# Graph attention: the mask turned by DMA transposes and added by TensorE with the identity as the stationary operand, on tiles of 128 rows

## The chip, the cores and the metric

The kernel runs on one core of one Trainium2 chip. The metric is the device time in microseconds (us), lower is better. Engines are called TensorE (PE in the profile; PEld is its weight loads), VectorE (DVE), ScalarE (ACT), GpSimd (POOL) and SyncE (SP, which only issues DMAs here).

## What is computed

Eight graphs of N = 1500 nodes with 64 features each, an adjacency matrix of 1500 x 1500 zeros and ones per graph (about 0.5% ones), four heads of 16 features. Everything is float32 in the reference:

```python
feats = einsum('bnf,hfo->bhno', h, kernel)
f_self = einsum('bnf,hfd->hbnd', h, attention_kernel)
f_other = einsum('bnf,hfd->hbdn', h, attention_kernel_2)
scores = einsum('hbnd,hbdm->hbnm', f_self, f_other)
masked = a_h * scores
masked = where(masked >= 0, masked, 0.2 * masked) / sqrt(16)
masked = masked + where(a_h == 0, -1e9, 0)
attn = softmax(masked, axis=-1) * where(a_h == 0, 0, 1)
y = relu(einsum('bhnm,bhmo->bhno', attn, feats) + bias)
x = layernorm(x + y)
```

## The kernel before

Nodes lie in 12 tiles of 125 rows (TILE, TILES). A chunk is four tiles of query nodes n (CT, CHUNK = 500); a graph has three chunks (CPG), the run 24 (CHUNKS, counted by k; c = k % 3 is the chunk's place in its graph). For a chunk the kernel goes over all 12 tiles mt of neighbour nodes m, in two steps u each (a pair of heads per step), so a chunk has 24 steps (STEPS) and the run 576. Scores are held transposed: neighbours m on the partitions, queries n along the free dimension.

A step on TensorE (L664 to L684) fills one of two score buffers in PSUM, two banks each. For each half j of the chunk it adds the mask and the product of keys and queries in the same accumulation. The mask is (adjacency - 1) x 1e30 in bf16, held with queries n on the partitions. It gets into the transposed scores by a matmul that has a block of the mask as the stationary operand and two identities side by side (eye_pair) as the moving one, 250 columns, two of them per half (L674). Keys and queries are stacks of 108 rows (three bf16 parts of each value, and 12 rows for the shift of the softmax), 250 columns per head, two heads per half (L680). ScalarE then writes Prelu of the scores from PSUM to exps in SBUF (L423), one call per step, and takes the exponential of a pair of steps one pair later (L403). TensorE multiplies them with the values, three pairs later (attend, L647, float32), in one PSUM bank per chunk (attended).

The shift of the softmax is minus the row maximum of the masked raw scores of each query. For the chunk ahead TensorE computes raw scores again with queries on the partitions (raw_scores, L622): a wide product of two banks and a narrow one of one bank for each of the 16 pairs of tile and head, in the tensor turn. VectorE adds the mask and reduces them (L462, L471; L449 for chunk 0). These products, the projections of the next graph (x_t, q_k, values) and the finish of the chunk before stand in slots, three per mt, by a table of uses that is worked out ahead (L137 to L181). Maxima of chunk k are computed from slot 25 of chunk k-2 to slot 25 of chunk k-1. The first four of a graph each wait for the key and query stacks of one head to land.

GpSimd builds the mask, four tiles per chunk, two chunks ahead (L292); it also makes the shift parts, adds the residual, normalizes, and splits the projections of the next graph (L297, L299). SP's queue issues, in order: in the second chunk of a graph the 48 DMAs of the next graph's stacks (load_stacks, L201 and L203); then four loads of adjacency rows of chunk k+3, each in two parts of 112 and 13 rows; the residual; x two graphs ahead; the store of chunk k-1; and the shift rows of chunk k+1 (L218).

Of the kernel before, what the change touches and what calls it, by code (L numbers as in the profile page):

```python
# [5 lines left out]
def graph_attention_resnorm(nc: bass.Bass, x: bass.AP, adj: bass.AP, w_value: bass.AP, w_self: bass.AP,  # L6
# [6 lines left out]
    TILE = 125  # L13
    TILES = N // TILE
# [4 lines left out]
    HALF = CHUNK // 2  # L19
# [8 lines left out]
    LAG = 3  # L28
    SLOTS = 3 * TILES

    ctx = ExitStack()
    with ctx:
# [7 lines left out]
        eye_pair = sb("eye_pair", [TILE, 2, TILE], BF16)  # L40
# [6 lines left out]
        adj_in = sb("adj_in", [TILE, CT, N])  # L47
# [3 lines left out]
        mask = sb("mask", [TILE, CPG, CT, N], BF16)  # L51
# [5 lines left out]
        part1 = sb("part1", [128, N], BF16)  # L57
        part2 = sb("part2", [128, N], BF16)
        part3 = sb("part3", [128, N], BF16)
        rest = sb("rest", [128, N])  # L60
# [9 lines left out]

        exps = sb("exps", [TILE, EXPS, 2, 2, HALF])

# [10 lines left out]
        scores = ctx.enter_context(nc.psum_tensor("scores", [TILE, 2, 2, 512], F32))  # L83
        turn = ctx.enter_context(nc.psum_tensor("turn", [128, 3, 512], F32))
        attended = ctx.enter_context(nc.psum_tensor("attended", [128, 512], F32))

        scores_banks = scores[:, :, :, :].rearrange("m s j n -> m (s j) n")
# [3 lines left out]
        adj_landed = [sem(f"adj_landed{t}") for t in range(CT)]  # L91
# [13 lines left out]
        mask_ready = sem("mask_ready")  # L105
        part1_ready = sem("part1_ready")
# [22 lines left out]
        def in_pairs(of, a):  # L129
            return of[:, a * N // 2:(a + 1) * N // 2].rearrange("p (q b n) -> p b q n", q=PAIRS, b=2)  # L130
# [59 lines left out]
        def load_rows(eng, dst, src, landed):  # L190

            eng.dma_start(dst[0:112], src[0:112]).then_inc(landed, 16)
            eng.dma_start(dst[112:TILE], src[112:TILE]).then_inc(landed, 16)

        def load_stacks(eng, g, heads):
            parts = (part1, part2, part3)
            order = ((0, 0), (0, 1), (0, 2), (1, 0), (1, 1), (2, 0))
            for h in heads:
                for n, (pq, pk) in enumerate(order):
                    rows = slice(n * D, (n + 1) * D)  # L200
                    eng.dma_start(q_stack[rows, g % 2, h, :], parts[pq][h * D:(h + 1) * D, :]  # L201
                                  ).then_inc(stacks_landed[h], 16)
                    eng.dma_start(k_stack[rows, g % 2, h, :], parts[pk][64 + h * D:64 + (h + 1) * D, :]  # L203
                                  ).then_inc(stacks_landed[h], 16)

        @block.sync
        def _(sp):
            def load_x(g):
                load_rows(sp, x_in, x[g].rearrange("(t p) f -> p t f", p=TILE), x_landed)

            def load_adj(k, t):
                rows = k % CPG * CHUNK + t * TILE
                load_rows(sp, adj_in[:, t, :], adj[k // CPG, rows:rows + TILE, :], adj_landed[t])

            def load_shifts(k):
                sp.wait_ge(narrow_read, use_no["shifts", k])
                n0 = k % CPG * CHUNK
                sp.dma_start(q_stack[PARTS:ROWS, par(k), :, n0:n0 + CHUNK],  # L218
                             shift_rows[PARTS:ROWS, :].rearrange("r (a n) -> r a n", a=1).to_broadcast(
                                 [3 * HEADS, HEADS, CHUNK])).then_inc(shifts_landed, 16)  # L220

            def load_residual(k):
                if k > 0:

                    sp.wait_ge(hidden_ready, k)
                rows = k % CPG * CHUNK
                sp.dma_start(residual[:, :, :], x[k // CPG, rows:rows + CHUNK, :].rearrange(
                    "(t p) f -> p t f", p=TILE)).then_inc(residual_landed, 16)

            def store_chunk(k):  # L230
                sp.wait_ge(normed_ready, k + 1)
                rows = k % CPG * CHUNK
                sp.dma_start(out[k // CPG, rows:rows + CHUNK, :].rearrange("(t p) f -> p t f", p=TILE),
                             normed[:, :, :]).then_inc(out_landed, 16)

            load_x(0)
# [7 lines left out]
            load_stacks(sp, 0, (0, 2))  # L244
            for k in (1, 2):
# [471 lines left out]
```

## Time and profile before

| | before |
|---|---|
| time, median of 3 runs | 1272.72 us (1269.45 to 1276.02) |
| profiled execution | 1272.92 us, span 1271.2 us |
| TensorE, matmuls | 1165.7 us busy (92%), 8560 instructions |
| TensorE, weight loads | 727.2 us (57%) |
| ScalarE | 1079.8 us (85%) |
| VectorE | 800.9 us (63%) |
| GpSimd | 349.0 us (27%) |
| granted TensorE clock, mean | 0.992 |
| DMA queue of SP | 64216 packets, 99.69 MB, 34.0% of 16 engines |

The page of the profile gives busy time per engine; TensorE's matmuls overlap in their records, so its share overstates how full the array is. Other views group instructions by line, sum up who waited for whom, list instructions in order of time, follow the chain of work that ended last, and give busy time by stretch. The merged rows of a timeline show the start of the first of a run of equal instructions and the time from there to the end of the last; the distance between two starts on TensorE is what a matmul costs in a stream. A line number is that of the kernel before.

### The profile page before, as it was taken

The numbers are of one execution on the slowest core, as the hardware profiler recorded it, in microseconds if no ns is written. First come the engines' busy times: TensorE is split into PE (matmuls) and PEld (weight loads), VectorE is DVE, ScalarE is ACT, GpSimd is POOL, SyncE is SP. The second block draws the span as 40 slices with busy tenths as digits, with TensorE's granted clock in tenths as the row PEclk, the third lists the DMA queues.
The fourth block names the chain that finished last, engine by engine and source line by source line (L and its number), as shares of the span: only waits on it lengthen the run. The fifth ranks groups of instructions, "written<-read, shape, count | busy, mean of one in ns | idle before, by whom it ended". The sixth has DMA issues, their size and how long they took to land.

```text
span 1271.2 us, 21838 instructions
## 1 busy us (share of the span) xinstructions
PE 1165.7 (92%) x8560; PEld 727.2 (57%) x8560; DVE 800.9 (63%) x1879; ACT 1079.8 (85%) x907; POOL 349.0 (27%) x482
## 2 busy tenths in 40 slices
PE   2768999999999999999999999999999999999984
PEld 1244666656665566656666566665666566666652
DVE  4846666766766666756767667666667567667500
ACT  1047799988999899998999899998999889999995
POOL 2041322232223422333322422233223323221211
PEclk9999999999999999999999999999999999999997
DMA  8680353314604264313534255042533036200000
GB/s 161 128 194 16 69 125 88 97 36 106 153 11 112 47 137 100 78 44 67 142 75 98 42 118 135 11 112 52 132 100 89 22 73 155 56 7 7 11 9 4
DMA packets 66848, 102.35 MB, mean 81 GB/s; under 512 B 47450, under 2 KB 48602, under 8 KB 66746
## 3 DMA queue, kind: packets, MB, share of 16 engines
q1 hardware_dynamic: 64216, 99.69, 34.0%
q10 hardware_dynamic: 2530, 1.28, 0.8%
q8 instruction: 67, 1.10, 0.4%
q14 instruction: 35, 0.29, 0.1%
HBM read 78.27 MB, written 3.07 MB: 64 GB/s over the span
## 4 chain that ended last, share of the span: by engine, by line
PE 75%; DVE 13%; ACT 6%; issue 3%; DMA 1%; POOL 1%; SPq 1%; ACTq 0%; DVEq 0%; POOLq 0%
PE turn L622 21%; PE scores L674 17%; PE attended L647 17%; PE scores L680 16%; DVE masked_out L462 7%; ACT exps L423 3%; ACT exps L403 2%; DVE masked_out L449 2%; DVE rest L498 1%; PE turn L582 1%; PE turn L616 1%; DVE masked_out L471 1%; ACT part L391 1%; PE turn L590 1%; DMA k_stack<-part 1%
## 5 line engine op out<-in xcount | busy, mean ns | idle before, releaser
L423 ACT ACTIVATE exps<-scores 125x1000 f32<-125x1000 f32 x576 | 572.6, 1013 | 161.0 <-PE scores L680 154.2
L462 DVE CUSTOM_DVE_ANT_0 masked_out<-turn,mask 125x1000 bf16<-125x1000 f32 x368 | 441.0, 1198 | 245.5 <-PE turn L622 238.3
L403 ACT ACTIVATE exps<-exps 125x2000 f32<-125x2000 f32 x288 | 540.8, 1879 | 0.0
L674 PE MATMUL scores<-eye_pair,mask 125*125 125x250 bf16 x2304 | 445.2, 275 | 10.9 <-ACT exps L423 7.3
L680 PE MATMUL scores<-q_stack,k_stack 108*125 108x250 bf16 x2304 | 437.8, 271 | 0.0
L622 PE MATMUL turn<-k_stack,q_stack 96*125 96x500 bf16 x1128 | 373.4, 396 | 47.2 <-DMA k_stack<-part 15.3
L674 PEld LDWEIGHTS scores<-eye_pair,mask 125*125 125x125 bf16 x2304 | 289.5, 136 | 124.6 <-issue 38.3
L647 PE MATMUL attended<-exps,values 125*32 125x500 f32 x2304 | 303.5, 598 | 2.6 <-ACT exps L403 2.6
L680 PEld LDWEIGHTS scores<-q_stack,k_stack 108*125 108x125 bf16 x2304 | 283.7, 138 | 0.0
L622 PEld LDWEIGHTS turn<-k_stack,q_stack 96*125 96x125 bf16 x1128 | 133.3, 137 | 260.4 <-DVE halves L462 109.7
L471 DVE CUSTOM_DVE_ANT_0 masked_out<-turn,mask 125x500 bf16<-125x500 f32 x368 | 248.1, 674 | 50.9 <-PE turn L622 45.8
L292 POOL TENSOR_SCALAR mask<-adj_in 125x1500 bf16<-125x1500 f32 x96 | 138.5, 1443 | 223.4 <-PE scores L680 195.2
L328 POOL TENSOR_TENSOR hidden<-hidden,bias_row 125x256 f32<-125x256 f32 x24 | 17.6, 732 | 331.4 <-DVE hidden L512 331.4
L647 PEld LDWEIGHTS attended<-exps,values 125*32 125x32 f32 x2304 | 45.6, 108 | 88.6 <-issue 78.7
L341 POOL TENSOR_SCALAR var_eps<-moments 125x4 f32<-125x4 f32 x24 | 4.8, 201 | 196.5 <-DVE moments L525 196.5
L348 POOL TENSOR_SCALAR normed<-hidden,moments,rstd 125x64 f32<-125x64 f32 x96 | 54.6, 583 | 2.7
L498 DVE TENSOR_TENSOR rest<-turn,part 128x375 f32<-128x375 f32 x32 | 16.1, 544 | 53.6 <-ACT part L391 53.6
L493 DVE COPY sums<-attended 128x500 f32<-128x500 f32 x24 | 16.2, 675 | 49.8 <-PE attended L647 49.8
L309 POOL TENSOR_SCALAR clipped<-top 125x16 f32<-125x16 f32 x24 | 4.8, 201 | 131.4 <-DVE top L482 90.5
L471 DVE DVE_READ_ACCUMULATOR2_ANT halves<- 125x1 f32 x368 | 30.6, 83 | 0.0
L462 DVE DVE_READ_ACCUMULATOR2_ANT halves<- 125x1 f32 x368 | 30.6, 83 | 0.0
L489 DVE CAST shift_rows<-turn 12x500 bf16<-12x500 f32 x24 | 16.4, 684 | 17.7 <-PE turn L611 17.7
(54 smaller groups left out, 365.9 us busy)
## 6 DMA issues: line engine op xcount, KB each, us to landing
adj_in<-in_adj_dram SPq DMA_DIRECT2D x96, 656.2 KB
q_stack<-part SPq DMA_DIRECT2D x180, 46.9 KB, 2.1
k_stack<-part SPq DMA_DIRECT2D x180, 46.9 KB, 2.1
adj_in<-in_adj_dram SPq DMA_DIRECT2D x96, 76.2 KB
residual<-in_x_dram SPq DMA_DIRECT2D x24, 125.0 KB
out_dram<-normed SPq DMA_DIRECT2D x24, 125.0 KB
x_in<-in_x_dram SPq DMA_DIRECT2D x8, 336.0 KB
q_stack<-shift_rows SPq DMA_DIRECT2D x24, 46.9 KB
```

What stands on the lines that cost most here:

```text
L292: gp.tensor_scalar(mask[:, k % CPG, t, :], adj_in[:, t, :], -1.0, MASKED, ALU.add, ALU.mult).then_inc(mask_ready, 1)
L348: last = gp.tensor_scalar(normed[:, t, :], hidden[:, t, :], moments[:, t, 0:1], rstd[:, t:t + 1], ALU.subtract, ALU.mult)
L403: act.activation(both, both, ACT.Exp, scale=SCALE).then_inc(probs_ready, 1)
L423: act.activation(exps[:, g % EXPS].rearrange("p j h n -> p j (h n)"), scores[:, g % 2, :, 0:CHUNK], ACT.Prelu, alpha=SLOPE).then_inc(leaky ...
L449: ve.tensor_tensor_reduce(out=masked_out[:, e % 2, :].rearrange("p (a m) -> p a m", a=CPG), in0=banks[0:TILE, 0:CPG, 0:CHUNK], in1=mask[:, ...
L462: ve.tensor_tensor_reduce(out=masked_out[:, 0, 0:2 * CHUNK].rearrange("p (a m) -> p a m", a=2), in0=wide[0:TILE, :, 0:CHUNK], in1=mask[:, ...
L471: ve.tensor_tensor_reduce(out=masked_out[:, 1, 0:CHUNK], in0=narrow[0:TILE, 0:CHUNK], in1=mask[:, k % CPG, t, 2 * CHUNK:N], scale=1.0, sca ...
L498: last = ve.tensor_tensor(in_pairs(rest, a)[:, odd], pairs_in_turn[:, odd], in_pairs(part1, a)[:, odd], ALU.subtract)
L622: return pe.matmul(into, q_stack[0:PARTS, par(k), h, n0:n0 + TILE], k_stack[0:PARTS, par(k), h, a * CHUNK:(a + 1) * CHUNK], start=True, st ...
L647: last = pe.matmul(attended[32 * h:32 * h + 32, 0:CHUNK], values[:, par(k), mt, h, :], exps[:, g % EXPS, :, h % 2, :], start=mt == 0, stop ...
L674: pe.matmul(scores[:, g % 2, j, 0:CHUNK].rearrange("m (h n) -> m h n", h=2)[:, :, s * TILE:(s + 1) * TILE], mask[:, c, 2 * j + s, m], eye_ ...
L680: last = pe.matmul(scores[:, g % 2, j, hp * HALF:(hp + 1) * HALF], k_stack[:, p, h, m], q_stack[:, p, h, n0:n0 + HALF], start=False, stop= ...
```

## The change

Tiles get 128 rows; the last tile of a graph has 92 (LAST). A chunk is 512 queries wide, the third of a graph 476 (width). The buffers that are transposed or multiplied as whole tiles are padded to 1536 (PADDED) and cleared at the start by VectorE.

The mask keeps its form (queries on the partitions), in two buffers instead of three. SP turns each of its tiles by a DMA transpose into mask_t, which has neighbours on the partitions. A step then has four matmuls in place of eight: per head, one that adds mask_t with the identity as stationary operand, and one of keys and queries, each 512 columns wide. The score buffers, exps and row maxima get 512 columns per bank in place of 500. A branch in which GpSimd adds the mask is there too, but the list of its steps (POOL_STEPS) is empty.

On SP's queue the transposes of chunk k+1 come at the start of chunk k, once the scores of chunk k-1 are done. Of the next graph's stacks head 0 goes ahead of them; heads 1 to 3 go between the loads of adjacency rows. The shift rows now go ahead of the store. Adjacency rows, x, residual and output move as 128 partitions, with an extra DMA for the last tile (80 and 12 rows for adjacency, 92 for the others). GpSimd makes its masks without waiting for the scores, behind waits for transposes and maxima, and goes through a list of places in the chunk (MASK_AT and so on). VectorE's statistics move from slot 18 to 29.

```diff
-    TILE = 125
-    TILES = N // TILE
+    TILE = 128
+    TILES = -(-N // TILE)
...
-        mask = sb("mask", [TILE, CPG, CT, N], BF16)
+        mask = sb("mask", [TILE, 2, CT, PADDED], BF16)
+        mask_t = sb("mask_t", [TILE, 2, TILES, CHUNK], BF16)
...
+            def turn_mask(k, t):
+                sp.wait_ge(mask_ready, CT * k + t + 1)
+                sp.dma_start(mask_t[:, k % 2, :, t * TILE:(t + 1) * TILE], mask[:, k % 2, t, :], transpose=True
+                             ).then_inc(mask_turned[k % 2], 16)
...
+            sp.wait_ge(padded, 1)
             load_x(0)
...
             load_stacks(sp, 0, (0, 2))
+            for t in range(CT):
+                turn_mask(0, t)
...
             for k in range(CHUNKS):
                 c, g = k % CPG, k // CPG
-                if c == 1 and g + 1 < GRAPHS:
+                stacks = c == 1 and g + 1 < GRAPHS
+                if stacks:
                     sp.wait_ge(part3_ready, g + 3)
-                    load_stacks(sp, g + 1, range(HEADS))
-                if k + 3 < CHUNKS:
+                    load_stacks(sp, g + 1, (0,))
+                if k + 1 < CHUNKS:
+                    if k > 0:
+
+                        sp.wait_ge(scores_full, STEPS * k)
                     for t in range(CT):
+                        turn_mask(k + 1, t)
+                for t in range(CT):
+                    if stacks and t + 1 < HEADS:
+                        load_stacks(sp, g + 1, (t + 1,))
+                    if k + 3 < CHUNKS:
                         sp.wait_ge(mask_ready, CT * (k + 2) + t + 1)
                         load_adj(k + 3, t)
                 load_residual(k)
                 if c == 0 and 2 <= g + 2 < GRAPHS:
                     sp.wait_ge(wide_full, use_no["x_t", g + 1])
                     load_x(g + 2)
+                if k + 1 < CHUNKS:
+                    load_shifts(k + 1)
                 if k > 0:
                     store_chunk(k - 1)
-                if k + 1 < CHUNKS:
-                    load_shifts(k + 1)
...
+                if k >= 2:
+
+                    gp.wait_ge(mask_turned[k % 2], 16 * CT * (k // 2))
+                    gp.wait_ge(top_ready, k - 1)
...
+            ve.memset(x_in[64:TILE, TILES - 1, :], 0.0).then_inc(padded, 1)
+            ve.memset(top[:, :, :, :], 0.0).then_inc(padded, 1)
+            ve.memset(mask[:, :, :, :], 0.0).then_inc(padded, 1)
+            ve.memset(halves[:, :, :, :, :], 0.0).then_inc(consts_ve, 1)
             ve.memset(values[:, :, :, :, :], 0.0).then_inc(consts_ve, 1)
...
-                pe.wait_ge(mask_ready, CT * (k + 1))
+                pe.wait_ge(mask_turned[k % 2], 16 * CT * (k // 2 + 1))
                 pe.wait_ge(shifts_landed, 16 * (k + 1))
...
                     for j in range(2):
-                        for s in range(2):
-                            pe.matmul(scores[:, g % 2, j, 0:CHUNK].rearrange("m (h n) -> m h n", h=2)[
-                                          :, :, s * TILE:(s + 1) * TILE],
-                                      mask[:, c, 2 * j + s, m], eye_pair[:, :, :], start=s == 0, stop=False,
-                                      skip_group_check=True)
-                        for hp in range(2):
-                            h, n0 = 2 * pair + hp, c * CHUNK + j * HALF
-                            last = pe.matmul(scores[:, g % 2, j, hp * HALF:(hp + 1) * HALF], k_stack[:, p, h, m],
-                                             q_stack[:, p, h, n0:n0 + HALF], start=False, stop=True,
-                                             skip_group_check=True)
+                        h = 2 * pair + j
+                        into = scores[0:rows, g % 2, j, 0:n]
+                        if u not in POOL_STEPS:
+                            pe.matmul(into, eye_b[0:rows, 0:rows], mask_t[0:rows, k % 2, mt, 0:n],
+                                      start=True, stop=False, skip_group_check=True)
+                        last = pe.matmul(into, k_stack[:, p, h, m0:m0 + rows], q_stack[:, p, h, n0:n0 + n],
+                                         start=u in POOL_STEPS, stop=True, skip_group_check=True)
                     last.then_inc(scores_full, 1)
```

## Rows read from the trace of the kernel before

**Rows 1.** The page, part 1: engine, busy us, share of the span, instructions.

```profile
PE 1165.7 (92%) x8560; PEld 727.2 (57%) x8560; DVE 800.9 (63%) x1879; ACT 1079.8 (85%) x907; POOL 349.0 (27%) x482
```

**Rows 2.** Busy us by stretch (instructions), granted clock, DMA share, GB/s.

```profile
71.00:138.00 67.00, 57.67 (x344) 34.31 (x344) 39.86 (x87) 43.62 (x38) 15.00 (x16) 0.95 0.46 107
582.00:631.00 49.00, 48.08 (x372) 30.69 (x371) 33.50 (x82) 44.30 (x39) 12.56 (x20) 1.00 0.46 106
1166.00:1209.00 43.00, 42.01 (x333) 27.21 (x329) 23.30 (x58) 42.20 (x36) 7.39 (x15) 1.00 0.04 8
```

**Rows 3.** Waits: engine, line, releaser, us in total, times, longest us.

```profile
ACT exps L423 <- PE scores L680: 154.2, 171, 52.0
```

**Rows 4.** Timeline of ScalarE near the end: start us, us, what.

```profile
1151.20 1.89 ACT L423 ACTIVATE exps<-scores 125x1000 f32<-125x1000 f32 x2
1152.97 1.88 ACT L403 ACTIVATE exps<-exps 125x2000 f32<-125x2000 f32 x1
1154.73 1.01 ACT L423 ACTIVATE exps<-scores 125x1000 f32<-125x1000 f32 x1
```

**Rows 5.** Timeline of TensorE in the middle of the run: start us, us, what.

```profile
619.07 0.38 PE L674 MATMUL scores<-eye_pair,mask 125*125 125x250 bf16 x2
...
619.94 0.38 PE L622 MATMUL turn<-k_stack,q_stack 96*125 96x500 bf16 x1
...
622.03 1.05 PE L647 MATMUL attended<-exps,values 125*32 125x500 f32 x8
623.00 0.42 PE L622 MATMUL turn<-k_stack,q_stack 96*125 96x500 bf16 x1
...
624.13 0.59 PE L622 MATMUL turn<-k_stack,q_stack 96*125 96x500 bf16 x2
```

**Rows 6.** Chain of work that ended last, 600 to 640 us: start, us, what.

```profile
611.74 0.43 PE turn L622 x2
```

**Rows 7.** Timeline of SP's queue around a graph's stacks: start us, us, what.

```profile
573.55 0.59 SPq L201 DMA_DIRECT2D q_stack<-part  x1
...
605.67 0.59 SPq L203 DMA_DIRECT2D k_stack<-part  x1
...
607.37 0.34 SPq L192 DMA_DIRECT2D adj_in<-in_adj_dram  x1
```

**Rows 8.** Timeline of POOL, same place.

```profile
579.77 6.01 POOL L292 TENSOR_SCALAR mask<-adj_in 125x1500 bf16<-125x1500 f32 x4 [6.32 <-PE scores L680]
```

**Rows 9.** DMA issues: what, queue, count, KB each, median us to landing.

```profile
q_stack<-part SPq DMA_DIRECT2D x180, 46.9 KB, 2.1
```

**Rows 10.** Timeline of SP's queue: first and last x load before 100 us.

```profile
0.79 0.39 SPq L192 DMA_DIRECT2D x_in<-in_x_dram  x1
...
91.43 5.46 SPq L193 DMA_DIRECT2D x_in<-in_x_dram  x1
```

**Rows 11.** Busy us by stretch, as rows 2, at the start.

```profile
0.00:8.00 8.00, 0.04 (x1) 0.05 (x1) 6.32 (x5) 1.28 (x1) 1.73 (x12) 1.00 0.36 64
...
22.00:36.00 14.00, 0.39 (x1) 0.29 (x2) 0.00 (x0) 0.00 (x0) 1.44 (x1) 1.00 1.12 144
```

**Rows 12.** Timeline of VectorE at the start: start us, us, what.

```profile
1.50 2.62 DVE L435 MEMSET values<- 125x3072 f32 x1 [1.50 <-PEq L706]
...
4.34 0.11 DVE L438 MEMSET shift_parts<- 125x64 uint32 x1
4.49 6.48 DVE L441 COPY k_stack<-own_head 12x6000 bf16<-12x6000 bf16 x2
12.92 1.00 DVE L498 TENSOR_TENSOR rest<-turn,part 128x375 f32<-128x375 f32 x2 [1.95 <-ACT part L391]
```

**Rows 13.** Timeline of TensorE at the start, with the wait before in brackets.

```profile
35.61 0.65 PE L622 MATMUL turn<-k_stack,q_stack 96*125 96x500 bf16 x1 [15.31 <-DMA k_stack<-part]
```

**Rows 14.** Groups of instructions: weight loads; busy us, mean ns, idle before.

```profile
L674 PEld LDWEIGHTS scores<-eye_pair,mask 125*125 125x125 bf16 x2304 | 289.5, 136 | 124.6 <-issue 38.3 <-ACT exps L423 35.3
...
L611 PEld LDWEIGHTS turn<-eye_pair,shift_parts 125*32 125x32 bf16 x96 | 5.4, 97 | 18.2 <-DVE halves L471 9.5 <-issue 8.8
```

More of the change, by code:

```diff
@@ L105, in graph_attention_resnorm @@
         mask_ready = sem("mask_ready")
+        mask_turned = [sem(f"mask_turned{p}") for p in range(2)]
+        mask_added = sem("mask_added")
         part1_ready = sem("part1_ready")
@@ L188, in par, with width, rows_of, adj_loads @@
             return (k // CPG) % 2
-        def load_rows(eng, dst, src, landed):
-            eng.dma_start(dst[0:112], src[0:112]).then_inc(landed, 16)
-            eng.dma_start(dst[112:TILE], src[112:TILE]).then_inc(landed, 16)
+        def width(k):
+            return CHUNK if k % CPG < CPG - 1 else N - (CPG - 1) * CHUNK
+        def rows_of(tile):
+            return TILE if tile < TILES - 1 else LAST
+        def adj_loads(k, t):
+            n = CT * k + t
+            return sum(1 + (at % TILES == TILES - 1) for at in range(n % ADJS, n + 1, ADJS))
+        def chunk_loads(k):
+            return k + 1 + (k + 1) // CPG
+        def pool_adds(k, u):
+            return len(POOL_STEPS) * k + sum(at <= u for at in POOL_STEPS)
         def load_stacks(eng, g, heads):
@@ L620, in raw_scores @@
             def raw_scores(k, t, h, a, into):
-                n0 = (k % CPG) * CHUNK + t * TILE
-                return pe.matmul(into, q_stack[0:PARTS, par(k), h, n0:n0 + TILE],
-                                 k_stack[0:PARTS, par(k), h, a * CHUNK:(a + 1) * CHUNK], start=True, stop=True)
+                n0, rows, m0 = (k % CPG) * CHUNK + t * TILE, rows_of(k % CPG * CT + t), a * CHUNK
+                return pe.matmul(into[0:rows, 0:width(a)], q_stack[0:PARTS, par(k), h, n0:n0 + rows],
+                                 k_stack[0:PARTS, par(k), h, m0:m0 + width(a)], start=True, stop=True)
             def early_top(e):
@@ L646, in attend @@
                     g = STEPS * k + 2 * mt + h // 2
-                    last = pe.matmul(attended[32 * h:32 * h + 32, 0:CHUNK], values[:, par(k), mt, h, :],
-                                     exps[:, g % EXPS, :, h % 2, :], start=mt == 0, stop=mt == TILES - 1,
+                    last = pe.matmul(attended[32 * h:32 * h + 32, 0:width(k)], values[m, par(k), mt, h, :],
+                                     exps[m, g % EXPS, h % 2, 0:width(k)], start=mt == 0, stop=mt == TILES - 1,
                                      skip_group_check=True)
```

192 lines of the change are left out of this document (111 added, 81 removed).

## The prediction

> **What bounds the kernel now.** I read the shares of busy time first: TensorE is at 92%, ScalarE at 85%, VectorE at 63% [rows 1]. Matmuls overlap in their records, so 92% alone does not make TensorE the bound. The busy times by stretch say more. In a chunk from the middle (582 to 631 us) TensorE is busy for 48.08 of 49 us, ScalarE for 44.30, VectorE for 33.50 and the DMA engines for 0.46 of the time; near the end (1166 to 1209 us), where few row maxima are left to compute, a chunk takes 43 us and ScalarE is busy for 42.20 of it; in the first chunk (71 to 138 us), into which the maxima of two chunks fall, TensorE is busy for 57.67 of 67 us only, since its products for the maxima wait for VectorE to read the ones before [rows 2]. The waits agree: ScalarE waited 154.2 us for scores of TensorE, of which 52 us are the start [rows 3]. So in 21 of 24 chunks TensorE's order of work sets the pace; the first is held by the row maxima, the last two (few maxima left) by ScalarE.
>
> How far TensorE's time can fall before ScalarE takes over is read from ScalarE's timeline at a place where it does not wait: two Prelus start 1.77 us before the exponential, and the exponential 1.76 us before the next Prelu [rows 4]. That is 3.53 us for a pair of steps, 42.4 us for the 12 pairs of a chunk and about 43.5 with the copies, against 49 now [rows 2]. The floor is 5 us per chunk away, so whatever TensorE saves should reach the end, in those 21 chunks.
>
> **TensorE, scores.** Before, a step is eight matmuls of 250 columns: four put the mask in, four multiply keys by queries. After, it is two of the one and two of the other, with 512 columns (476 in the third chunk of a graph). The columns stay: 8 x 250 = 2000 before, and 4 x (512 + 512 + 476)/3 = 2000 on average after. Only what a matmul costs beside its columns can go. The timeline shows one step from 619.07 to 619.94, 0.87 us for the eight [rows 5]. At the granted clock of 1.0 (the 2.4 GHz level in [rows 2]) 250 columns are 104.2 ns, so each has 0.87/8 - 0.1042 = 4.6 ns on top. The chain of work that ended last has two matmuls of 500 columns in 0.43 us [rows 6], which is 208.3 + 6.7 each. Four of them are then 0.85 to 0.86 us in place of 0.87. I take 18 ns per step (four fixed parts of 4.6 ns less). 504 steps (21 chunks of 24) x 18 ns = 9.1 us off. Bounds: nothing, if the fixed part grows with the width as the 6.7 ns suggest, and 15 us if a matmul of 512 columns has no more on top than the best rows here.
>
> The halved number of weight loads (from eight to four a step) brings nothing by itself: they lie under the matmuls, as 0.109 us per matmul of 104.2 ns of columns shows [rows 5]. Row maxima, value products, Prelu and exponential keep their sums of columns: 1500 per pass before and after. Chunks one and two of a graph get 2.4% longer and the third 4.8% shorter, which cancels. The last, ScalarE-bound chunk of the run is a third one (2 us shorter), the one before it is a second one (1 us longer): I count 0 to -1 us and leave it out.
>
> **The DMA transposes.** Each chunk gets four, of 128 x 1536 bf16, 393 KB each. The mask of chunk k+1 is turned when chunk k begins and is wanted 48 us later, so their own time is hidden. What they cost lies on SP's queue, which is in order, and it matters where a graph's key and query stacks are issued. Before, the 48 stack DMAs go out from 573.55 to 606.3, 0.68 us apart on average [rows 7]. After, head 0's twelve go out first (they end at 581.7), then four transposes (their wait for the scores of the chunk before is over by 579.8, when POOL passes the same wait [rows 8]), and then heads 1, 2 and 3 with a mask row load (0.34 us) between them. With X for SP's time per transpose, head 3's last stack is issued at 581.7 + 4X + 36 x 0.68 + 3 x 0.34 = 607.2 + 4X, and it lands 2.1 us later, at 609.3 + 4X [rows 9]. TensorE wants it for the row maximum that runs at 624.13 [rows 5]. So X may be up to (624.1 - 609.3)/4 = 3.7 us before anything waits. Queued behind that wait on TensorE is everything, scores first, and ScalarE behind them.
>
> No transpose is in this trace, so X is bounded by rows: 0.34 us for a plain load [rows 7], and 5.46 us for the second x load, issued into a queue that is full [rows 10]. The nearest is the load of x, which is also made of 256-byte pieces (1500 of them against 1536); into an empty queue its first part is issued in 0.39 us [rows 10]. I take 1 to 3 us, below the limit, and 0 us in the sum. The transfers: during the first 8 us, where x and the weights are all that moves, the DMA engines are busy for 0.36 x 8 = 2.9 us [rows 11]. At 3 us each, four transposes are 12 us per chunk beside 0.46 of 49 us (23 us) [rows 2], which fits.
>
> **The start.** VectorE gets a fill of the mask buffer in front: 128 x 12288 bf16. The fill of the values (3072 f32) takes 2.62 us, and a bf16 buffer of 128 elements is filled as 64 words [rows 12]. So it is 6144 words, 5.2 us, or 10.5 us if it went by elements. VectorE is free at 10.97 now and is wanted at 12.92 [rows 12]: 5.2 + 0.4 (small fills) - 1.95 = 3.7 us late, 9 at the worst. The cover for it: the first row maximum waits until 35.61 for a stack to land [rows 13], with the DMA engines full from 22 to 36 us (share 1.12) [rows 11], so part of the delay is taken up by a queue that drains meanwhile. I take 2 us, with 0 to 9 as bounds.
>
> **Sum.** The profiled execution has 1272.92 us, a span of 1271.2 and 1.7 around it; the median is 1272.72, so it stands for the runs. 1272.9 - 9.1 + 2.0 = 1265.8; with the up to 1 us of the last chunks, 1265.
>
> **Rivals.**
> 1. Weight loads count after all. A load of 125 columns lasts 136 ns and one of 32 columns 97 ns [rows 14]. It is not covered where TensorE comes from the value product to scores or maxima (288 times) or from a wait, perhaps once more in a pair. If a load of 128 columns went as quickly as one of 32, that is 39 ns x 288 to 576 = 11 to 22 us, and the time 1243 to 1254. For it: the change widens every bf16 weight to exactly 128 columns; against: nothing here shows a load whose time doesn't grow with its columns. 0.15.
> By the Trainium skill (TensorE: Matmul & The Clock Gate, "Weight-path perf modes") such a thing exists: loads of bf16 weights are sped up when there are exactly 128 of them, automatically by the compiler. The trace of before has no bf16 load of 128 columns, so it neither agrees nor disagrees.
> 2. Nothing gained. The part beside the columns is 6.7 ns or more at 512, TensorE's saving falls under 3 us, and the start costs 2 to 4: 1271 to 1277. 0.25.
> 3. Slower: the transposes hold SP too long. It decides from X = 3.7 us. Above it TensorE waits at head 3's first maximum once in each of the seven changes of graph, for 4(X - 3.7) us. At X = 5.5 that is 7.2 x 7 = 50 us and 1315; at X = 8, 120 us and 1385. For it: a full queue makes an x load of similar pieces take 5.46 us; against: the queue is not full there, with a share of 0.46. 0.2, most of it near the limit.
> 4. The change doesn't do what it says, for instance TensorE waits for turned masks at each chunk: needs four transposes to take over 45 us. 0.02, with rival 3.
>
> **Chances.** The forecast (1258 to 1271) has 0.4, rival 1 0.15, rival 2 0.25, rival 3 and 4 0.2. A difference of 0.5% (6.4 us) is about what a measurement of this kernel can tell from none. Faster by more than that (under 1266.4): 0.15 and three quarters of 0.4, 0.43. Slower (over 1279): rivals 3 and 4 and the bad end of the start, 0.24. The same: 0.33. The range reaches to 1247, into rival 1, and to 1305, where X is 5.1.
>
> **What would show it.** Right: score matmuls 0.85 us for a step, starts about 213 to 217 ns apart; SP's transposes at 1 to 4 us; head 3's maximum without a wait; ScalarE's wait for scores down by about 9 us. Rival 1: weight loads of scores clearly under 136 ns, and the step from value product to scores shorter than 0.97 us [rows 5]. Rival 3: an idle time of TensorE before the row maxima, put down to a k_stack or q_stack DMA, seven times. The forecast fails above all if X is over 3.7 us, or if the fill takes 10 us.

## The result, and the profile after

The changed kernel takes 1256.77 us (median of four runs, 1254.68 to 1258.54) against 1272.28 us: a ratio of 0.9874, 95% interval 0.9857 to 0.9891. That is 16 us less where 7 were forecast: inside the range, in the direction forecast, and more than double the size. It lies below the likeliest band (1258 to 1271 us) and above that of rival 1 (1243 to 1254 us), in neither. The place at which I looked for the time gave less than I had put down for it, and a rival to which I had given 0.15 gave the rest.

From the page of the changed kernel, part 1 and a part of part 3 (line 697 is the row maxima's product, 722 the value product, 752 the mask's matmul, 754 that of keys and queries, 495 Prelu, 246 the transposes):

```profile
PE 1138.2 (91%) x6178; PEld 400.1 (32%) x6256; DVE 806.7 (64%) x1883; ACT 1075.9 (86%) x907; POOL 353.9 (28%) x482
...
q1 hardware_dynamic: 214112, 137.44, 43.7%
```

TensorE's matmuls are busy for 27 us less, its weight loads for 327 us less [rows 1]. Half as many loads for the scores and the mask would account for some 290 us of overlapping busy time (289.5 us was one of the two groups [rows 14], the other is about as large), and there is something more in it. The groups of weight loads of the changed kernel, kept apart by shape:

```profile
L752 PEld LDWEIGHTS scores<-mask_t,eye_b 128*128 128x128 bf16 x1056 | 103.8, 98 | 173.8 <-ACT exps L495 38.6 <-issue 36.8
L697 PEld LDWEIGHTS turn<-k_stack,q_stack 96*128 96x128 bf16 x1032 | 87.3, 98 | 310.9 <-DVE halves L537 107.3 <-issue 85.8 <-DVE rest L573 19.4
...
L752 PEld LDWEIGHTS scores<-mask_t,eye_b 92*92 92x92 bf16 x96 | 11.8, 122 | 12.7 <-ACT exps L495 3.6
```

A load of 128 columns lasts 98 ns, as long as one of 32 had; one of 125 had 136 [rows 14], and one of 92, in this same kernel, has 122. More columns take less time, if they are 128.

The steps themselves, on TensorE's timeline: four matmuls start 0.22 us apart, and the next product starts 0.87 us after the step's first. With 476 columns they are 0.203 us apart, so a step takes 0.81 us. The mean over the three chunks of a graph is 0.85 us, against 0.87 before [rows 5].

```profile
608.70 0.38 PE L752 MATMUL scores<-mask_t,eye_b 128*128 128x512 bf16 x1
608.92 0.38 PE L754 MATMUL scores<-q_stack,k_stack 108*128 108x512 bf16 x1
609.14 0.38 PE L752 MATMUL scores<-mask_t,eye_b 128*128 128x512 bf16 x1
609.36 0.38 PE L754 MATMUL scores<-q_stack,k_stack 108*128 108x512 bf16 x1
609.57 0.80 PE L697 MATMUL turn<-k_stack,q_stack 96*128 96x512 bf16 x3
```

Busy time by stretch shows a second chunk of a graph, a third one, and the end of the run from the last chunk's first step (chunks begin at the first key-query matmul of every 24th step); first the changed kernel, then the kernel before at the same places:

```profile
575.20:624.00 48.80, 47.39 (x269) 17.23 (x273) 33.45 (x80) 44.82 (x39) 12.36 (x20) 1.00 0.64 150
624.00:670.30 46.30, 44.82 (x256) 16.72 (x256) 32.93 (x80) 43.40 (x38) 13.44 (x20) 1.00 0.43 104
1195.20:1254.80 59.60, 38.32 (x224) 11.16 (x222) 5.02 (x24) 44.67 (x39) 12.06 (x18) 0.87 0.03 7
```

```profile
582.20:631.10 48.90, 47.98 (x372) 30.59 (x371) 33.45 (x81) 44.20 (x39) 12.46 (x20) 1.00 0.46 106
631.10:679.00 47.90, 46.78 (x354) 29.99 (x353) 32.89 (x80) 44.97 (x38) 13.72 (x20) 1.00 0.29 70
1209.40:1271.20 61.80, 40.49 (x320) 23.44 (x318) 5.04 (x24) 46.61 (x39) 12.08 (x18) 0.89 0.03 7
```

The chunks of 512 queries are hardly shorter than those of 500 (48.8 against 48.9 us), and the chunk of 476 is 1.6 us shorter. The end of the run, held by ScalarE on a chunk of 476, is 2.2 us shorter. Per query all of them have gained.

The transposes, from the DMA issues of the page, and the queue of SP around a graph's stacks, with TensorE's product that needs head 3:

```profile
mask_t<-mask SPq DMA_TRANSPOSE x96, 4.2
```

```profile
572.27 0.40 SPq L270 DMA_DIRECT2D out_dram<-normed  x1
...
573.14 0.60 SPq L226 DMA_DIRECT2D q_stack<-part  x1
...
581.08 7.93 SPq L246 DMA_TRANSPOSE mask_t<-mask  x4
589.05 0.92 SPq L226 DMA_DIRECT2D q_stack<-part  x1
...
613.28 0.59 SPq L228 DMA_DIRECT2D k_stack<-part  x1
```

```profile
617.09 0.60 PE L697 MATMUL turn<-k_stack,q_stack 96*128 96x512 bf16 x2
```

A transpose takes 7.93/4 = 2.0 us of SP here (the median record of all 96 is 1.8) and lands in 4.2 us. The share of SP's DMA queue rises from 34.0 to 43.7%, but other DMAs changed with the tiles too. The run tiny_copy below, in which 88 of the 96 transposes are small copies, has 29.0%: (0.437 x 1254.8 - 0.290 x 1254.2)/88 = 2.1 us of all 16 engines for each transpose. Head 3's last stack is issued at 613.28 and lands 2.2 us later (the median, counted from the start of the issue), at 615.5, 1.6 us ahead of its use at 617.09. That is much closer than forecast, and the first row tells why: the stacks start behind a store of normalized rows at 572.27.

### The profile page after: what moved, and what is told of

Same layout as the page of the kernel before. It is cut to its first block, busy times and chain, and to the rows that moved or that the text cites. A ratio compares the mean times of both kernels' runs of the same rounds, so it can differ in the third digit from the quotient of the medians.

```text
span 1254.8 us, 17294 instructions
## 1 busy us (share of the span) xinstructions
PE 1138.2 (91%) x6178; PEld 400.1 (32%) x6256; DVE 806.7 (64%) x1883; ACT 1075.9 (86%) x907; POOL 353.9 (28%) x482
## 3 DMA queue, kind: packets, MB, share of 16 engines
q1 hardware_dynamic: 214112, 137.44, 43.7%
## 4 chain that ended last, share of the span: by engine, by line
PE 74%; DVE 15%; ACT 6%; issue 3%; POOL 1%; SPq 1%; DMA 0%; DVEq 0%; ACTq 0%; POOLq 0%
PE turn L697 20%; PE attended L722 17%; PE scores L754 17%; PE scores L752 15%; DVE masked_out L537 8%; ACT exps L495 3%; ACT exps L474 2%; DVE masked_out L524 2%; DVE rest L573 1%; DVE masked_out L546 1%; PE turn L657 1%; PE turn L691 1%; ACT part L460 1%; PE turn L665 1%; PE turn L686 1%
## 5 line engine op out<-in xcount | busy, mean ns | idle before, releaser
L495 ACT ACTIVATE exps<-scores 128x1024 f32<-128x1024 f32 (+3 forms) x576 | 567.8, 1009 | 142.7 <-PE scores L754 137.7
L537 DVE CUSTOM_DVE_ANT_0 masked_out<-turn,mask 128x1024 bf16<-128x1024 f32 (+1 forms) x368 | 449.8, 1222 | 238.6 <-PE turn L697 230.6
L474 ACT ACTIVATE exps<-exps 128x2048 f32<-128x2048 f32 (+3 forms) x288 | 539.8, 1875 | 0.0
L754 PE MATMUL scores<-q_stack,k_stack 108*128 108x512 bf16 (+3 forms) x1152 | 432.4, 375 | 9.4 <-DMA q_stack<-shift_rows 4.1
L752 PE MATMUL scores<-mask_t,eye_b 128*128 128x512 bf16 (+3 forms) x1074 | 403.6, 376 | 7.7 <-ACT exps L495 7.7
L697 PE MATMUL turn<-k_stack,q_stack 96*128 96x512 bf16 (+1 forms) x1128 | 361.5, 385 | 44.8 <-DVE halves L537 16.2
L722 PE MATMUL attended<-exps,values 128*32 128x512 f32 (+3 forms) x2304 | 303.6, 599 | 3.0 <-ACT exps L474 3.0
L546 DVE CUSTOM_DVE_ANT_0 masked_out<-turn,mask 128x476 bf16<-128x476 f32 (+1 forms) x368 | 238.8, 649 | 46.2 <-PE turn L697 43.2
L752 PEld LDWEIGHTS scores<-mask_t,eye_b 128*128 128x128 bf16 (+1 forms) x1152 | 115.6, 100 | 186.5 <-ACT exps L495 42.2
L352 POOL TENSOR_SCALAR mask<-adj_in 128x1500 bf16<-128x1500 f32 x96 | 143.1, 1491 | 20.5 <-DMA adj_in<-in_adj_dram 12.1
```

The costliest lines, as they stand in the source:

```text
L352: gp.tensor_scalar(mask[0:rows, k % 2, t, 0:N], adj_in[0:rows, n % ADJS, :], -1.0, MASKED, ALU.add, ALU.mult).then_inc(mask_ready, 1)
L474: act.activation(both, both, ACT.Exp, scale=SCALE).then_inc(probs_ready, 1)
L495: act.activation(exps[m, g % EXPS, :, 0:width(k)], scores[m, g % 2, :, 0:width(k)], ACT.Prelu, alpha=SLOPE).then_inc(leaky_done, 1)
L537: ve.tensor_tensor_reduce(out=masked_out[n, 0, 0:2 * CHUNK], in0=wide[n, :, :].rearrange("n b m -> n (b m)"), in1=mask[n, k % 2, t, 0:2 * ...
L546: ve.tensor_tensor_reduce(out=masked_out[n, 1, 2 * CHUNK:N], in0=narrow[n, 0:N - 2 * CHUNK], in1=mask[n, k % 2, t, 2 * CHUNK:N], scale=1.0 ...
L697: return pe.matmul(into[0:rows, 0:width(a)], q_stack[0:PARTS, par(k), h, n0:n0 + rows], k_stack[0:PARTS, par(k), h, m0:m0 + width(a)], sta ...
```

## The experiments

All times are medians beside runs of the kernel before on the same chip; the base of the changed kernel in these sessions:

> The changed kernel once more, as the base of the runs beside it. All theories: 1256 to 1258 us, 15 to 16 us below the kernel before.

It took 1256.12 us, ratio 0.9867 (0.9848 to 0.9885).

**Is it the width of the loads or the number of the matmuls?** Three kernels: the changed one with 127 columns per load, the changed one with its matmuls cut in two, and the kernel before with 128 columns per load.

```diff
 cols127 (raw_scores, and likewise the scores' two matmuls)
+                if k > 0:
+                    rows = min(rows, TILE - 1)
                 return pe.matmul(into[0:rows, 0:width(a)], q_stack[0:PARTS, par(k), h, n0:n0 + rows],
 split256
+                        cuts = ((0, n // 2), (n // 2, n))
+                        for lo, hi in cuts:
+                            pe.matmul(scores[0:rows, g % 2, j, lo:hi], eye_b[0:rows, 0:rows], ...
+                        for lo, hi in cuts:
+                            last = pe.matmul(scores[0:rows, g % 2, j, lo:hi], k_stack[:, p, h, m0:m0 + rows], ...
 b128_all (raw_scores, and likewise the scores' matmuls)
-                return pe.matmul(into, q_stack[0:PARTS, par(k), h, n0:n0 + TILE],
+                rows = 128 if n0 + 128 <= N else TILE
+                return pe.matmul(into[0:rows], q_stack[0:PARTS, par(k), h, n0:n0 + rows],
```

> The changed kernel with bf16 stationary operands of 127 columns instead of 128 (scores, mask and row maxima, from the third step on); the 128th row of each such product keeps old values, so the output is not the reference's there. Theory W (part of the gain is that loads of exactly 128 columns are short, 98 ns against 136): the loads go back to about 137 ns, and where a load is not covered by a matmul some 35 to 40 ns come back, about 100 to 300 times: 1260 to 1268 us. Rival M (all of the gain is fewer, wider matmuls and the ends of the run): the loads get longer but stay hidden, 1256 to 1258 us.

> The changed kernel with each matmul of the scores and of the mask cut into two of half the columns, eight matmuls and eight loads per step as before the change. Theory M of the prediction (the fixed part of a matmul, 4.6 ns, times four per step): 504 to 576 steps x 18 ns, plus 9 to 10 us, 1266 us. Rival (width does not matter, the gain is in the loads of 128 columns): 1256 to 1259 us, as the loads still have 128 columns and lie under matmuls of 106 ns.

> The kernel before with stationary operands of 128 columns in scores, mask and row maxima (three rows of the neighbouring tile more, which nobody reads; the last tile keeps 125). Theory W: the loads fall to 98 ns and the steps' matmuls stay at about 108 ns; 4 to 11 us faster than the kernel before, 1262 to 1268 us. Rival M: no change, 1271 to 1273 us.

With 127 columns the changed kernel takes 1267.99 us, ratio 0.9953 (0.9939 to 0.9968): 11.9 us of the 16 are gone for one column less. Cut in two it takes 1261.41, ratio 0.9907 (0.9890 to 0.9924): 5.3 us more than its base, where my term says 10. The kernel before with loads of 128 takes 1261.4 us, ratio 0.9903 (0.9883 to 0.9923): 11 us less, without a transpose and with eight matmuls per step. The loads account for 11 to 12 us, from both sides. The number of matmuls accounts for 5 us, which the intervals of the two ratios leave open between 2 and 8; the 16 us less the 11 of the kernel before leave 5 as well, with the ends of the run in them. The groups of loads of the run with 127 columns, then of the kernel before with 128:

```profile
L756 PEld LDWEIGHTS scores<-mask_t,eye_b 128*127 128x127 bf16 x1052 | 145.0, 138 | 135.1 <-ACT exps L495 37.2 <-issue 32.2
L699 PEld LDWEIGHTS turn<-k_stack,q_stack 96*127 96x127 bf16 x1008 | 125.3, 137 | 266.1 <-DVE halves L537 106.1 <-issue 70.6 <-DVE rest L573 18.3
```

```profile
L676 PEld LDWEIGHTS scores<-eye_pair,mask 125*128 125x128 bf16 x2112 | 199.8, 98 | 152.3 <-issue 42.8 <-ACT exps L423 28.7
L623 PEld LDWEIGHTS turn<-k_stack,q_stack 96*128 96x128 bf16 x1032 | 87.2, 98 | 254.3 <-DVE halves L462 101.5 <-issue 95.4 <-DVE shift_rows L489 17.6
```

**Where do the loads cost time?** The prediction had them under the matmuls, and there they are in a stream. Two more runs of the kernel before have 128 columns in one kind of load only, and two of the changed kernel 127 in one kind only.

```diff
 b128_scores: the 128 columns of b128_all in the mask's and the scores' matmuls only
 b128_tops: those of raw_scores only
 tops127, scores127: the 127 columns of cols127 in raw_scores only, in the mask's and the scores' matmuls only
```

> The kernel before with stationary operands of 128 columns in scores and mask only; the row maxima keep 125. If the gain of the loads arises where a score matmul follows another kind (value product or row maximum): most of the 11 us stay, 1261 to 1264 us. Rival (it arises at the second of two row-maximum matmuls, whose starts went from 262 to 221 ns apart with loads of 128): 1266 to 1270 us, less than half of it.

> The kernel before with stationary operands of 128 columns in the row maxima's products only; mask and scores keep 125. Theory R (a load costs time only where TensorE restarts after a wait, and that is nearly always at a product for the row maxima): 8 to 10 us of the 11 us, 1262 to 1265 us, and the second of two such matmuls starts about 221 ns after the first instead of 262. Rival (only all loads together bring it, since the array must not be held by a slow load anywhere): 1268 us or more.

> The changed kernel with 127 columns in the stationary operands of the row maxima only; the 128th row of each such product keeps old values. Theory R: most of the 12 us that 127 columns everywhere cost, 1264 to 1267 us. Rival: 1256 to 1260 us, the loss then being in the loads of scores and mask.

> The changed kernel with 127 columns in the stationary operands of scores and mask only; the 128th row of each such product keeps old values. Theory R: 1257 to 1260 us, as these loads lie under matmuls. Rival: 1264 to 1268 us.

| run | us | ratio to before (95%) |
|---|---|---|
| b128_scores | 1270.96 | 0.9989 (0.9976 to 1.0001) |
| b128_tops | 1265.15 | 0.9946 (0.9927 to 0.9965) |
| tops127 | 1264.43 | 0.9951 (0.9936 to 0.9967) |
| scores127 | 1256.82 | 0.9892 (0.9876 to 0.9908) |

My expectation of b128_scores failed on both counts: I had written 1261 to 1264 for one theory and 1266 to 1270 for the other, and it hardly moved. The row maxima's loads alone make 0.54% (7 us) in the kernel before; taken back in the changed kernel they cost 0.9951 - 0.9867 = 0.84% (11 us). Scores and mask make 0.1 and 0.25%, 1 to 3 us. In the kernel before the two parts come to 0.65% and both together to 0.97%; the intervals are too wide to say whether the rest is more than noise.

The place is seen on TensorE's timeline, where it comes from the value product to a single product of the row maxima and then to the mask. First the kernel before; then 128 columns for the row maxima only; then 128 columns for scores and mask only:

```profile
572.43 1.05 PE L647 MATMUL attended<-exps,values 125*32 125x500 f32 x8
573.40 0.42 PE L622 MATMUL turn<-k_stack,q_stack 96*125 96x500 bf16 x1
573.66 0.38 PE L674 MATMUL scores<-eye_pair,mask 125*125 125x250 bf16 x2
```

```profile
557.42 1.05 PE L648 MATMUL attended<-exps,values 125*32 125x500 f32 x8
558.40 0.39 PE L623 MATMUL turn<-k_stack,q_stack 96*128 96x500 bf16 x1
558.62 0.38 PE L675 MATMUL scores<-eye_pair,mask 125*125 125x250 bf16 x2
```

```profile
570.47 1.05 PE L647 MATMUL attended<-exps,values 125*32 125x500 f32 x8
571.45 0.42 PE L622 MATMUL turn<-k_stack,q_stack 96*125 96x500 bf16 x1
571.71 0.38 PE L675 MATMUL scores<-eye_pair,mask 125*128 125x250 bf16 x2
```

The product behind the value product starts 0.97 to 0.98 us after it in all three, so nothing is gained there. The saving is one matmul later: 0.26 us before, 0.22 with a wide load of the row maximum, and 0.26 again when only the mask's load is wide. So it is the load of the first matmul behind the value product that stands open, and not that of the second. Where a score step comes first it is the same (from the first of the mask's matmuls to the second 158 ns with 125 columns and 118 with 128, against 109 to 110 in a stream). For the row maxima's matmuls the starts lie 214 ns apart in a stream, 261 or 262 where the first load stands open with 125 columns, and 221 or 222 with 128: 48 ns are open against 7 or 8.

The kernel before has 373 such open loads, 275 of them behind the value product, and most of these without a wait: in 232 the next matmul starts at its shortest distance from the value product. The other 98 stand after a wait or behind another kind of product, so the restart after a wait, the reason given in theory R, is the smaller part, though its three times were met within 0.2 us (b128_tops, tops127, scores127). The row maxima have the larger part because they mostly come first behind the value product (219 times, a score step 65 times). With 128 columns wherever there is a next tile, 34 open loads are left; 339 fewer at 40 ns each are 13.6 us, of which 11 reached the end. Why the load is not covered behind the value product, no run shows: it differs from the others in its type (float32) and in its 32 columns.

**Do the transposes and SP's queue cost anything?** One run has almost no transposes, two have twice and three times as many, and one has three times as many with the statistics where they were before the change.

```diff
 tiny_copy
-                sp.dma_start(mask_t[:, k % 2, :, t * TILE:(t + 1) * TILE], mask[:, k % 2, t, :], transpose=True
+                    sp.dma_start(mask_t[:, k % 2, 0, t * TILE:t * TILE + 32], mask[:, k % 2, t, 0:32]
 turn2, turn3 (range(1) and range(2))
+                for x in range(2 - 1 if k > 1 else 0):
+                    i = (CT * (k - 2) + t) * (2 - 1) + x
+                    if i >= 3:
+                        sp.wait_ge(again[i % 3], 16 * (i // 3))
+                    sp.dma_start(scratch[:, i % 3], mask[:, k % 2, t, :], transpose=True
+                                 ).then_inc(again[i % 3], 16)
 turn3_early
-            MASK_AT, RESIDUAL_AT, NORM_AT, SHIFT_AT, SPLIT_AT = (1, 3, 7, 9), 13, 23, 17, 22
+            MASK_AT, RESIDUAL_AT, NORM_AT, SHIFT_AT, SPLIT_AT = (1, 3, 7, 9), 13, 15, 17, 22
-            REST_AFTER, STATISTICS_AT = 2, 29
+            REST_AFTER, STATISTICS_AT = 2, 18
```

> The changed kernel with the DMA transposes of all chunks but the first two replaced by plain copies of 32 columns with the same waits and semaphores, so the mask that TensorE adds is an old one; the exponential's scale is 1e-30 so that its values stay finite. Theory (the transposes are hidden: 2.0 us each on SP's queue, under the 3.7 us from which a wait would start): the same as the changed kernel, 1255 to 1258 us. Rival (they slow the stacks or other transfers somewhere): 1248 to 1253 us, with TensorE's stall ahead of the first row maxima of a graph shorter.

> The changed kernel with every transpose issued three times (two of them into a scratch buffer), from the third chunk on. SP's time for a tile of the mask goes from 2.0 to about 6 us. By the prediction's rival 3 a wait starts at 3.7 us per tile and costs 4 x (6 - 3.7) = 9 us in each of the seven changes of graph: 1257 + 64 = 1321 us, with TensorE idle ahead of the first row maxima behind a stack DMA. Rival (the queue has more room, or other work fills the wait): 1257 to 1275 us.

> The changed kernel with every transpose issued twice from the third chunk on, 4.0 us of SP's time per mask tile. By the prediction's threshold of 3.7 us: 4 x 0.3 x 7 = 8 us more than the changed kernel, 1265 us. By the account read from the run with three (the store of the chunk before waits until about 572 us for statistics that the change moved to slot 29, and holds the stacks behind it for 6.5 us, so the threshold is 3.7 - 6.5/4 = 2.1 to 2.3 us): 4 x 1.8 x 7 = 50 us more, 1300 to 1310 us.

> The run with three transposes per tile, with VectorE's statistics back at slot 18 and GpSimd's normalization ahead of its shift, as before the change. If the moved statistics hold the stacks behind the store of the normalized rows, the stacks go out about 6.5 us earlier and each of seven changes of graph gets shorter by that: 1354 - 45 = 1309 us. Rival (the stacks wait for the parts that GpSimd splits, or for the DMA engines, as the transposes triple): 1345 to 1354 us.

Without the transposes (those of the first two chunks stay) the time is 1255.92 us, ratio 0.9861 (0.9848 to 0.9875), the same: they are hidden. Three times as many take 1353.82 us (1.0632, 1.0617 to 1.0647), 97 us more where I had written 64, and twice as many 1300.9 us (1.0227, 1.0203 to 1.0251), 45 us more. So rival 3 exists, and its threshold was not at 3.7 us. By the slack of 1.6 us read above it lies at 2.0 + 1.6/4 = 2.4 us, only 0.4 above what the change uses. The kernel with three confirms the mechanism on SP's queue, in TensorE's waits and in the clock of such a chunk:

```profile
610.99 0.60 SPq L228 DMA_DIRECT2D q_stack<-part  x1
...
618.65 2.47 SPq L248 DMA_TRANSPOSE mask_t<-mask  x1
```

```profile
PE turn L709 <- DMA k_stack<-part: 70.3, 20, 8.8
```

```profile
612.80:677.50 64.70, 53.53 (x269) 18.19 (x273) 33.82 (x81) 45.05 (x39) 16.34 (x22) 0.87 0.77 162
```

Six of the seven second chunks in which stacks are issued are 63 to 66 us long there instead of 48.8, and 56 to 58 with twice as many; the first of them takes 57.3 and 49.7. The threshold of 2.4 gives 4 x (5.9 - 2.4) = 14.0 and 4 x (4.0 - 2.4) = 6.4 us more, where the six have 14 to 17 and 7 to 9. The rest goes with the granted clock, which is 1.00 in such a chunk of the changed kernel, 0.94 with twice as many transposes and 0.87 with three times as many. With the statistics and the normalization earlier (turn3_early) the time is 1323.61 us (1.0405, 1.0383 to 1.0426), 30 us less than turn3, where I had written 45. The stacks do start earlier:

```profile
594.94 0.59 SPq L228 DMA_DIRECT2D q_stack<-part  x1
...
602.60 1.49 SPq L248 DMA_TRANSPOSE mask_t<-mask  x1
```

They are issued 7.7 us ahead of the transposes there as well, but the transposes now start with the chunk (602.5) instead of 5.6 us into it, and cannot start sooner, as they wait for the scores of the chunk before. So at most 5.5 of the 6.5 us count. Six of the seven changes of graph gained 4 to 6 us each, and the first gained nothing (57.5 us against 57.3).

**The start.** The fill of the mask buffer is cut to the columns and rows that are read without being written.

```diff
-            ve.memset(mask[:, :, :, :], 0.0).then_inc(padded, 1)
+            ve.memset(mask[:, :, :, N:PADDED], 0.0)
+            ve.memset(mask[64:TILE, :, CT - 1, 0:N], 0.0).then_inc(padded, 1)
```

> The changed kernel with the fill of the mask buffer cut to what is read without being written (36 columns, and the last tile's rows from 64 on), about 1.8 us in place of 5.2. Prediction's term (2 us of the start are this fill): 1254 to 1255 us, first row maxima 2 us earlier. Rival (the start waits for the DMA engines, the fill is wholly hidden, as the first product for the maxima began at 35.24 us after and 35.61 before): 1256 to 1258 us and the same 35.2 us.

It takes 1255.63 us (0.9856, 0.9841 to 0.9872), no difference that can be told. VectorE's and TensorE's timelines of the changed kernel and then of this one:

```profile
2.36 5.18 DVE L509 MEMSET mask<- 128x6144 uint32 x1 [1.23 <-issue]
...
18.95 1.02 DVE L573 TENSOR_TENSOR rest<-turn,part 128x384 f32<-128x384 f32 x2
```

```profile
35.24 1.41 PE L697 MATMUL turn<-k_stack,q_stack 96*128 96x512 bf16 x3 [8.79 <-DMA k_stack<-part]
```

```profile
13.22 1.02 DVE L574 TENSOR_TENSOR rest<-turn,part 128x384 f32<-128x384 f32 x2
```

```profile
34.73 1.41 PE L698 MATMUL turn<-k_stack,q_stack 96*128 96x512 bf16 x3 [14.00 <-DMA k_stack<-part]
```

VectorE is 5.7 us earlier and the first product for the row maxima 0.5 us.

**What bounds it.** The mask's matmuls are left out.

```diff
-                        if u not in POOL_STEPS:
+                        if g < 2:
```

> The changed kernel without the mask's matmuls on TensorE (from the third step on; the exponential's scale is 1e-30 so that its values stay finite), everything else as it is. Theory of what bounds it (TensorE sets the pace, ScalarE needs 42.4 us plus copies per chunk): TensorE loses 24 x 0.43 = 10 us of work per chunk, and chunks fall to ScalarE's 43 to 44 us from 48.5 on average, about 100 us off, 1150 to 1165 us. Rival (row maxima on VectorE and their hand-over hold it): 1180 us or more.

It takes 1200.53 us (0.9428, 0.9409 to 0.9447), against 1150 to 1165 by my account, and is in the range of the rival there (1180 us or more). A third chunk, a second and a first chunk of a graph, and a wait of TensorE in the second:

```profile
181.70:224.00 42.30, 37.31 (x209) 10.83 (x208) 32.83 (x81) 42.30 (x38) 13.73 (x21) 1.00 0.44 115
273.10:323.10 50.00, 42.67 (x226) 12.98 (x225) 33.51 (x81) 44.32 (x39) 17.22 (x22) 0.90 0.62 147
502.80:552.00 49.20, 42.12 (x207) 11.18 (x206) 32.67 (x79) 45.00 (x39) 18.46 (x22) 0.90 0.41 109
```

```profile
314.66 1.01 PE L697 MATMUL turn<-k_stack,q_stack 96*128 96x512 bf16 x2 [2.63 <-DMA k_stack<-part]
```

The third chunk shows ScalarE's floor, busy for 42.30 of 42.3 us. The second one stays at 50 us, no shorter than with the mask: TensorE waits for a k_stack DMA there, and SP's queue is on the chain that ended last with 17% (1% before and after). The first one, in which no stacks are issued, takes 49.2 us against 50.6 with the mask. I had the floor of 43.5 us for every chunk; only the third ones reach it. What holds the first ones is not isolated by a run. Their granted clock is 0.90, and they have the projections of the next graph in them.

**A version with both.** Short fill, and stacks padded to 1536 columns, so that the last tile's loads, too, have 128 columns.

```diff
-        k_stack = sb("k_stack", [ROWS, 2, HEADS, N], BF16)
+        k_stack = sb("k_stack", [ROWS, 2, HEADS, PADDED], BF16)
-                            pe.matmul(into, eye_b[0:rows, 0:rows], mask_t[0:rows, k % 2, mt, 0:n],
+                            pe.matmul(into, eye_b[0:have, 0:rows], mask_t[0:have, k % 2, mt, 0:n],
```

> The changed kernel with the short fill, and the stacks padded so that the last tile of each graph, too, has stationary operands of 128 columns (92 before, whose loads took 122 ns against 98). If short loads are a matter of exactly 128 columns, the last tile's loads fall to 98 ns, and a twelfth of the 11 us is left to gain: 1254 to 1255 us. Rival: the loads stay at 122 ns because of the few rows or the tile's place, and the time stays at 1255.6 us.

```profile
L756 PEld LDWEIGHTS scores<-mask_t,eye_b 92*128 92x128 bf16 x96 | 9.4, 98 | 14.0 <-ACT exps L495 3.7
```

The loads of the last tile fall from 122 to 98 ns with 92 rows of operand, so it is the columns that count, and not the rows. The time is 1255.64 us (0.9868, 0.9850 to 0.9887), no gain that can be measured: the last tile is a twelfth of the loads.

## Why the prediction was right and wrong

**What bounds the kernel** was right for the forecast's purpose: what TensorE saved reached the end. It was too wide beyond it, as the run without the mask's matmuls shows.

**Scores, the count of matmuls** was right as a mechanism and its term was mis-sized: 18 ns per step forecast, 9.1 us in all, and 5.3 us measured at the end (9 ns for each of 576 steps, with 2 to 8 us left open by the intervals). On TensorE's timeline a step gets about 13 ns shorter (0.867 us for eight matmuls, 0.854 on average for four), as each of the wider matmuls has about 1 ns more beside its columns. That the fixed part grows to the 6.7 ns of [rows 6] is not borne out.

**The weight loads are the step that failed.** I wrote that the halved number of loads "brings nothing by itself: they lie under the matmuls, as 0.109 us per matmul of 104.2 ns of columns shows", and put nothing for them in the sum. That row is from a stream. Behind the value product the first load is not covered, and it became shorter not by being one of fewer but by having 128 columns. Both facts stood in rival 1, with its price (39 ns for 288 to 576 places, 11 to 22 us, 1243 to 1254 us), and the measured 11 to 12 us are its lower end. Its places, from the value product to scores or maxima or from a wait, were right too: the trace shows 373 open loads, 275 of them behind the value product, at 40 ns. One of its signs did not come: the step from the value product to the next matmul stays at 0.97 us, and the saving shows one matmul later. The Trainium skill, TensorE: Matmul & The Clock Gate, "Weight-path perf modes", has loads of exactly 128 bf16 columns sped up; by that rule, the traces agree: 98 ns at 128 columns, 138 at 127 and 122 at 92, and 7 against 48 ns left open behind the value product. The forecast of the likeliest case should have carried the rival's 11 us or at least given it a larger share than 0.15; with it, 1265 - 11 = 1254.

**The transposes** cost nothing, as predicted, and SP's time per transpose (2.0 us) fell in the 1 to 3 us that I took. The estimate by the Trainium skill, DMA: Bandwidth & Descriptors, "Queues, rings and completion order" and what follows it, was 2.6 us; the trace has 2.0. The threshold was wrong: 3.7 us forecast, about 2.4 us by the slack and the runs with more transposes. Of the steps that the change moves I priced the order on SP's queue, but not the move of VectorE's statistics from slot 18 to 29. It delays the normalization, and the store that waits for it stands ahead of the stacks. Had the transposes taken 3 us, inside my range for them, the change would by an estimate have lost 4 x 0.6 x 7 = 17 us, all of its gain. That they took 2.0 was luck as far as my account goes: it had no row for them.

**The start** was priced at +2 us and cost nothing: the fill took 5.18 us as worked out, and VectorE was 6.0 us late where I had 3.7 (18.95 against 12.92 [rows 12]), all of it behind the stacks' DMAs. The first scores came at 70.8 us against 71.3.

**The end** was left out with 0 to -1 us and gave -2.2 us, since the last chunk has 476 queries and ScalarE sets its pace.

Together: 5 (matmuls) and 11 to 12 (loads) come to the 16 us that were measured. The start (0.5 us) and the end (2.2 us) lie inside the uncertainty of these two terms, and no run separates them.

## What to carry to other kernels

Before counting a weight load as hidden, look for the places where the stream of like matmuls breaks, behind a product of another kind or after a wait, and count those instead of the matmuls: here 48 ns of a load of 125 columns stood open at each. Give bf16 stationary operands exactly 128 columns where the buffers allow it, even if the results of the extra ones are read by nobody; in the kernel before that alone was worth 0.97%, in a change of one line per matmul. When a step is moved, follow what waits for it through the in-order queues: a store that waits for statistics can hold a load behind it.

## What the runs showed of the hardware

A bf16 load of 128 columns is recorded with 98 ns, one of 127 with 138, one of 125 with 136, one of 92 with 122 and one of 32 with 97; the number of rows (92, 96, 108, 125 or 128) makes no difference. In the first matmul behind a float32 value product, or after a wait, 7 or 8 ns of a 128-column load stand open against 48 of a 125-column one; the difference of 40 ns is about the 38 between their records. It is the first matmul's own load, as the runs with 128 columns in one kind of load show. A DMA transpose of 128 x 1536 bf16 from SBUF to SBUF took 1.8 to 2.0 us of SP's queue, 4.2 us to land, and 2.1 us of all 16 DMA engines.
